# Two layers on one core: the mixer's halves in sequence, the last tile finished by itself, a new merge of the steps

### What is the reference?

```python
x = x + mixer(_layernorm(x))      # xz = x @ in_proj.T; conv over 3 taps; gate = sigmoid(mean(dt));
                                  # h = gate*h + (1-gate)*xs along T; (h*silu(z) + D*xs) @ out_proj.T
x = x + fp4_ffn(_layernorm(x))    # 352 wide, blocks of 16 quantized to FP4, weights and activations
x = x + attention(_layernorm(x))  # 16 heads of 8, a shared rotary part of 32, causal softmax over 1024
x = x + ternary_ffn(_layernorm(x))# 512 wide, exact gelu, each linear on rows divided by their rms
```

### What does the change do?

In the mixer, the first half's logit stands right behind its projection, and the second half's projection and logit stand ahead of the first half's out projection. In the last half of the last sequence, the final step takes three tiles and then the last tile alone, with a PSUM bank, a rms and a store of its own. ORDER is another merge of the same tracks, and WARM has other places and counts (477 in all).

```diff
 ORDER = (
-    "mmmmmmmmwmmmnmmnnnnmmmmmmwmnmmmaammmmmmmmmmmaambaanabbbabbnnnbbwwwnaaaawwaaaaaaaaaaaaaabbabaaaabbbbabbbnaaaaaaanbnnnbnbb"
...
+    "mmmmmmmmmwnnmmmmmmmmmnnmmmmnmmmmmmmmmannmmmaambaabaabwbbbbawwwaaaaaaaawaanwanabaaaaaabbbaaabaabbabbbbaaaaaaabbnbbbbnnbbn"
...
 WARM = {
-    ("turn", "A", 0, 0): 82, ("mix", 0, 0): 106, ("mix", 0, 1): 116, ("turn", "B", 0, 0): 42, ("hq", 0, 0): 83,
-    ("hq", 0, 2): 25, ("turn", "C", 0, 0): 47, ("ckv", 0, 0): 11, ("max", 0, 0): 73, ("max_rows", 0): 18,
+    ("turn", "A", 0, 0): 82, ("logit", 0, 0): 12, ("xs", 1, 0, 0): 22, ("mix", 0, 1): 27, ("turn", "B", 0, 0): 99,
+    ("fp4_turn", 1): 102, ("logit", 1, 0): 12, ("hq", 0, 2): 19, ("turn", "C", 0, 0): 36, ("ckv", 0, 0): 11,
+    ("max_rows", 0): 55,
 }
...
-        for c in C:
-            out += [("xs", b, c, ct) for ct in cts]
-        for c in C:
-            out += [("z", b, c, ct) for ct in cts]
-            out += [("logit", b, c)]
-            for name in ("drive", "scan", "glu", "skip"):
-                out += [(name, b, c, ct) for ct in cts]
-            out += [("mix", b, c)]
+        def part(c, *names):
+            return [(name, b, c, ct) for name in names for ct in cts]
+
+        out += part(0, "xs") + [("logit", b, 0)] + part(0, "z") + part(1, "xs") + part(0, "drive", "scan", "glu", "skip")
+        out += [("logit", b, 1), ("mix", b, 0)] + part(1, "z", "drive", "scan", "glu", "skip") + [("mix", b, 1)]
         return out
...
         if name == "down2":
-            first = a[1] % self.half == 0
+            b, n = a[0], a[1] % self.half
+            first = n == 0 or n == self.half - 1 and (b, a[1] // self.half) == self.late
             return ([s], ("finish", a[0], a[1] // self.half)) if first else ([], None)
...
+        FINISHED = ((0, TH),), ((0, TH - 1), (TH - 1, TH))
...
-            for h in range(2 * B):
-                sp.wait_ge(s_x4, h + 1)
-                sp.dma_start(out_dram[:, h * TH:(h + 1) * TH, :], x[:, h * TH:(h + 1) * TH, :]).then_inc(s_out, 16)
-            sp.wait_ge(s_out, 16 * 2 * B)
+            finished = [(h * TH + t0, h * TH + t1) for h in range(2 * B) for t0, t1 in FINISHED[h == 2 * B - 1]]
+            for n, (t0, t1) in enumerate(finished):
+                sp.wait_ge(s_x4, n + 1)
+                sp.dma_start(out_dram[:, t0:t1, :], x[:, t0:t1, :]).then_inc(s_out, 16)
+            sp.wait_ge(s_out, 16 * len(finished))
...
             def finish(b, c):
-                chunk = slice(b * TB + c * TH, b * TB + (c + 1) * TH)
...
+                for t0, t1 in FINISHED[(b, c) == LATE]:
+                    chunk = slice(b * TB + c * TH + t0, b * TB + c * TH + t1)
+                    v = rms2[:, chunk]
+                    if (b, c) == LATE:
+                        pool.wait_ge(s_late, t1)
+                    else:
+                        pool.wait_ge(s_ss2, (2 * b + c + 1) * TH)
+                    link(nc.gpsimd.tensor_tensor(v, ss2[:, chunk], half_pos[:, 0:t1 - t0], ALU.pow))
...
             def finish(b, c):
                 i0 = b * TB + c * TH
...
+                for n, (t0, t1) in enumerate(FINISHED[(b, c) == LATE]):
+                    src = bank[BANKS["down2", b, c * TH + t0]]
+                    dve.wait_ge(s_rms2, 2 * b + c + n + 1)
+                    link(nc.vector.reciprocal(rinv2[:, i0 + t0:i0 + t1], rms2[:, i0 + t0:i0 + t1]))
+                    dve.wait_ge(s_dn2, i0 + t1)
+                    for t in range(t0, t1):
...
+                    ins.then_inc(s_x4, 1)
```

### What did one profiled run look like?

The page is one execution under the profiler, slowest core; times in us unless marked ns, Lnnn a source line. Parts: engine busy times, 40 slices in busy tenths (PEclk is TensorE's granted clock), DMA queues, the critical chain, the costliest instruction groups (busy, mean ns, idle before and its releaser), DMA issues.

```text
span 488.7 us, 8787 instructions
## 1 busy us (share of the span) xinstructions
PE 437.7 (90%) x3292; PEld 239.9 (49%) x3292; DVE 380.9 (78%) x698; ACT 245.8 (50%) x405; POOL 100.9 (21%) x152
## 2 busy tenths in 40 slices
PE   7998998898797887978989999998789899989896
PEld 7487557666344432432453435563333433334775
DVE  4658999999967898888899987968895797631554
ACT  4231142221553624717526675765537467888782
POOL 4201212213124320102310113432300113112221
PEclk9999999999989999998999999999999999989999
DMA  6300000058476100000002632004730000000001
GB/s 160 90 2 1 1 0 2 2 145 195 115 174 151 45 1 0 2 0 1 1 1 62 156 92 67 17 2 112 187 90 1 2 0 2 2 1 1 23 21 45
DMA packets 30474, 24.12 MB, mean 49 GB/s; under 512 B 4897, under 2 KB 30177, under 8 KB 30433
## 3 DMA queue, kind: packets, MB, share of 16 engines
q1 hardware_dynamic: 29920, 23.50, 19.2%
q10 hardware_dynamic: 512, 0.07, 0.1%
HBM read 6.67 MB, written 4.19 MB: 22 GB/s over the span
## 4 chain that ended last, share of the span: by engine, by line
PE 56%; DVE 27%; issue 6%; ACT 6%; POOL 3%; DMA 2%; ACTq 0%; DVEq 0%; POOLq 0%
PE banks L1111 51%; DVE mx L1029 9%; DVE my L1029 5%; PE banks L1127 4%; ACT probs L770 3%; DVE xn L864 2%; DMA Qs<-negm 1%; DVE bst L855 1%; DVE qr L939 1%; POOL probs L635 1%; POOL rstd L579 1%; DVE xc L902 1%; DVE qm L936 1%; DVE qr L941 1%; DVE qa L933 1%
## 5 line engine op out<-in xcount | busy, mean ns | idle before, releaser
L770 ACT ACTIVATE probs<-banks 128x1024 f32<-128x1024 f32 (+2 forms) x160 | 143.1, 940 | 69.9 <-PE banks L1111 68.5
L1029 DVE TENSOR_REDUCE mx<-banks 128x2 f32<-128x1024 f32 (+2 forms) x112 | 123.2, 1143 | 22.0 <-PE banks L1111 21.3
L1111 PE MATMUL banks<-Ks,Qs 120*128 120x512 f16 (+3 forms) x384 | 92.6, 327 | 10.1 <-DVE mx L1029 3.5
L1111 PE MATMUL banks<-Qs,Ks 121*128 121x512 f16 (+3 forms) x384 | 85.1, 335 | 8.4 <-DVE mx L1029 4.8
L1111 PE MATMUL banks<-probs,vaug 128*32 128x512 f32 (+3 forms) x768 | 82.0, 506 | 5.4 <-POOL probs L635 5.2
L635 POOL TENSOR_SCALAR_AFFINE_SELECT probs<-probs 128x512 f32<-128x512 f32 x64 | 42.8, 669 | 200.1 <-ACT probs L770 200.0
L1111 PEld LDWEIGHTS banks<-Qs,Ks 121*128 121x128 f16 x384 | 29.5, 99 | 75.7 <-issue 22.8
L1111 PEld LDWEIGHTS banks<-Ks,Qs 120*128 120x128 f16 x384 | 35.8, 98 | 47.7 <-ACT probs L770 9.4
L1029 DVE TENSOR_REDUCE my<-banks 128x2 f32<-128x768 f32 (+3 forms) x48 | 47.9, 1042 | 5.1 <-PE banks L1111 4.8
L1111 PE MATMUL banks<-mask_qk,identb 128*128 128x128 bf16 x256 | 48.5, 219 | 0.0
L1111 PE MATMUL banks<-zerob 128*128 128x128 bf16 x603 | 36.7, 223 | 1.8 <-POOL ident L548 1.8
(11 more groups left out here) (162 smaller groups left out, 615.5 us busy)
## 6 DMA issues: line engine op xcount, KB each, us to landing
Qs<-rsplit SPq DMA_DIRECT2D x48, 128.0 KB
Ks<-rsplit SPq DMA_DIRECT2D x48, 128.0 KB
split_scratch<-split SPq DMA_DIRECT2D x24, 128.0 KB, 2.4
Qs<-split_scratch SPq DMA_DIRECT2D x16, 96.0 KB
Ks<-split_scratch SPq DMA_DIRECT2D x16, 96.0 KB
out_dram<-x SPq DMA_DIRECT2D x4, 256.0 KB, 2.3
x<-L_attn_x_dram SPq DMA_DIRECT2D x2, 256.0 KB, 3.3
cossin<-rotary_dram SPq DMA_DIRECT2D x1, 512.0 KB, 3.5
```

Of the source, the lines that this page charges most:

```text
L770: nc.scalar.activation(probs[k % 2][:, h0:h0 + nh, 0:w], src, ACT.Exp, scale=SCALE).then_inc(s_exp, 1)
L1029: nc.vector.tensor_reduce(dst, src, AX, ALU.max).then_inc(s_mx, 1)
L1111: return nc.tensor.matmul(o, l, r, start=start, stop=stop)
```

### What were the times without the change?

| item | value |
|---|---|
| time, median of 3 | 488.55 us |
| profiled execution | 490.43 us, its span 488.7 us |
| TensorE matmuls (PE) | 437.7 us, 90% of the span, 3292 instructions |
| VectorE (DVE) | 380.9 us, 78% |
| ScalarE (ACT) | 245.8 us, 50% |
| GpSimd (POOL) | 100.9 us, 21% |
| matmuls of zeros | 603, 36.7 us |
| granted TensorE clock | 0.99 of full speed over the span |

### What was predicted before the run?

The prediction took VectorE as the limit behind the head, up to the first attention units, with engines alternating beyond 120 us. Gains of 6.5 us at the head and 1.0 at the end sum to 7.5: 481.0 us, between 474.5 and 486.5.

### What happened to the run time?

The edit saved 1.4% of the run time.

| | before | after |
|---|---|---|
| time, median of 4 | 488.15 us (487.42 to 488.89) | 480.88 us (479.79 to 481.97) |
| profiled execution | 490.43 us, span 488.7 us | 479.79 us, span 478.0 us |
| TensorE matmuls | 437.7 us, 90% | 433.2 us, 91% |
| VectorE | 380.9 us, 78% | 381.7 us, 80% |
| matmuls of zeros | 603, 36.7 us | 477, 32.0 us |

The ratio is 0.9862, 95% interval 0.9836 to 0.9889: faster, by 7.3 us between the medians, which is under 2% but clear of the noise.

A forecast was written before the change was run, and what follows sets the result against it.

The forecast's parts named there:

- The main cause: First mixer half: logit right behind its projection starts 6.4 us earlier, so VectorE can gain its 5.70 us idle before the gate.
- the head's share: Mixer at the head: VectorE's idle of 5.70 us before the gate and 2.15 after the skip, together 7.85; 6.5 counted.
- The merge: Attention stage: can give some lead back; as rival, TensorE and VectorE wait on each other, losing 9 us: 490 us; slower 0.09.
- the work beyond 120 us: Behind the head, where TensorE, VectorE and ScalarE alternate: the later work was claimed to be equal.
- The zeros: TensorE's matmuls of zeros, 477 for 603: they ran ahead of engine waits, so fewer are no gain by themselves.
- Travelling through: Beyond 120 us: the lead should mostly reach the end, less what the new merge gives back; 6.5 of 7.85 us counted.
- The end: After the last down projection: residual work falls from 1.13 to about 0.28 us, 0.85 gained, some tenths on the store: 1.0 us.

### Why the time came out where it was predicted, and which steps missed

The prediction was 481.0 us, and the kernel takes 480.88. The main cause was right and so, nearly, is the sum; but the head's share was sized low, the part that the new merge plays in it was not seen, and an agreement to 0.1 us is in part luck, since the terms read from the traces of before and after add up to 9.5 us, where 7.5 were forecast and the medians show 7.3.

**The main cause holds.** It was said that the first mixer's gate is late because its logit stands behind the other half's projection, and that VectorE's idle time of 5.70 us ahead of it and 2.15 us behind it could be had. The gate came 6.33 us earlier (21.86 us for 28.19), and VectorE, busy 10.66 of the 20 us from 20 to 40 us before, is busy 16.49 after. The second half's residual of that mixer came 7.06 us earlier (43.11 us for 50.17), and by ScalarE's copy of the fourth attention output, where both kernels have done the same steps, the lead is 8.2 us. Putting the old sequence back in the first mixer alone, with matmuls of zeros added so that TensorE's granted clock stayed at 1.00 from 20 to 80 us, brought the time from 480.88 to 491.43 us; all of its 9.5 us at the first latent were lost by that same residual (52.63 us for 43.11). The earlier gate of the first mixer, with a merge that makes room for it, is the main cause of the gain: 7.1 us of lead by that residual.

**The head was sized low.** Of the 7.85 us of VectorE's idle time, 6.5 were counted. The two idle times fell by 5.5 us (5.70 to 1.74 and 2.15 to 0.64), and a new one of 1.06 us stands ahead of the second half's gate; up to the second half's residual VectorE idles 6.1 us less in all and does 1.0 us less work, which makes the lead of 7.06. Up to ScalarE's copy of the first latent the lead grows to 8.9 us, and this last 1.8 goes with the new merge and its zeros, not with the sequence: the stretch from the residual to the latent took 46.9 us before, and 44.8 to 45.0 under the new merge, whether the mixers had the old or the new sequence.

**The merge was taken for a cost only.** The prediction let it do no more than give some of the lead back. In the runs neither half of the change gained without the other. The new sequence in the old merge, with 61 matmuls of zeros for 222 in the mixer, took 499.69 us, 12.3 over before: the gate was as early as after (21.83 us), but VectorE did the other sequence's statistics and normalization first (drive at 27.30 us, after at 22.32, before at 28.68), so that 1.4 us of lead were left there and 0.2 by the second half's residual. TensorE's waits of 7.54, 3.15 and 3.20 us went with a granted clock of 0.83 from 40 to 80 us, and how much of the loss is the clock's is not shown. The reverse, the old sequence in the new merge, took 499.51 us, and 496.06 with the clock held. What a step costs here depends on what stands around it.

**The second mixer.** The prediction took the work beyond 120 us as equal, though the other sequence's mixer, which runs beside the first attention units, has the new sequence too. With the old sequence in that mixer alone the kernel took 486.40 us, 5.5 more: TensorE waits 3.29 us for the first half's skip, its out projection then takes 3.45 us, and VectorE waits 3.54. But that is no gain over before: in the kernel before the same out projection waits for nothing and takes 2.00 us, as after, and from the first latent to the fourth attention output the kernel before takes 86.0 us and the kernel after 86.7. So the later work is about equal, as was said, and the terms found by undoing parts (10.6 and 5.5 us) add up to more than the 7.3 us gained because each is measured under a merge that was not made for it.

**The zeros.** That fewer zeros are no gain by themselves was not tested by a run that changes them alone in the kernel before; but they are not free to move. In the old sequence under the new merge TensorE idled 5.83 us, and behind that its out projection took 3.78 us, at a granted clock of 0.50 from 34 to 40 us, which is the lower of the two levels, 1.2 and 2.4 GHz. With 200 more zeros, 100 of them in that wait and 22 right ahead of the out projection, it took 2.05, the granted clock from 20 to 80 us rose from 0.86 to 1.00, and the first latent came 4.8 us earlier. The Trainium skill, "TensorE: Matmul & The Clock Gate", section "HAM oscillation — how this bites in real kernels", tells of a kernel whose matmuls fall back to half clock in each wait for data. These traces agree, with 3.78 us against 2.05 for the same 16 matmuls.

**Travelling through.** The forecast was that the lead mostly travels through the later stages and that the new merge may give some back. From the fourth attention output to the end the new merge took 303.1 to 303.9 us in six traces and the old one 301.4 to 306.4 in four, the old end's 1.3 us taken off, so that the lead does mostly travel through. The lead of 8.2 us and the end's 1.3 make 9.5; the medians show 7.3. Part of this lies in the trace of before (490.43 us, where the median is 488.15), with a granted clock of 0.83 from 430 to 440 us. With only the end split, the old program ran at 486.02 us, its median, with the clock at 1.00 there: against that trace the lead is 8.0 us at the fourth output, the new merge gives 1.8 back behind it, and with the end's 1.3 the gain is 7.5. One pair of traces does not settle it. A gain of the new merge behind the first four attention units is not shown: with the old one put back there the kernel took 483.62 us, 2.7 more, with overlapping intervals and 2.0 of it ahead of the place that was changed.

**The end.** 0.85 us and some tenths on the store were forecast, 1.0 together; the traces show 1.27 us, 0.77 on the residual and 0.50 on the store. Alone it took 486.01 us against 487.42, a ratio of 0.9984 (0.9960 to 1.0008), which the times by themselves don't resolve.

### What carries over to other kernels?

Where one engine is full for a long stretch, look ahead of that stretch for the last time that it idled, and see whether what it waited for stands in a queue behind work that nothing needs yet. Change the sequence and the merge around it together, and fill the new waits of TensorE at the same time: either half of such a change alone can be slower than the start (499.7 and 499.5 us here, around 488 before and 480.9 after). To price one half, undo it with the clock held, and compare the traces at a place where both programs have done the same work. Then look whether the kernel before had the loss at all: a part undone under an order made for its successor can show a wait (3.29 us here) that the start never had.

### What was not expected?

A wait of TensorE costs beyond its own length: behind the 7.54 us wait of the kernel with the new sequence under the old merge, the granted clock was 0.54 from 46 to 50 us, and the out projection there took 3.67 us instead of 2.05; from 50 to 60 us the clock was at 1.00 again, and it fell anew with the next waits, to 0.84 from 60 to 70. The first latent came at 102.98 us, where it came at 97.03 us before with the later gate. And a merge cut and joined at a place where the two had not done the same steps took 502.29 us, some 15 more than the kernel before, while a join at an equal place lost 2.7 us or less against the kernel after.
